# The first stages, the router's logits and the final sums of a two-layer mixture-of-experts kernel: order and division of work changed

**Profile.** How to read it: one execution, slowest core, us unless ns; L and a number is a source line. 1 busy time by engine, 2 the same in 40 slices (tenths; PEclk the granted TensorE clock), 3 DMA queues, 4 the chain that set the end, 5 groups by cost and what they waited for, 6 DMA issues and landing times.

```text
span 360.9 us, 8032 instructions
## 1 busy us (share of the span) xinstructions
PE 350.2 (97%) x2788; PEld 218.8 (61%) x2789; DVE 236.0 (65%) x595; ACT 165.8 (46%) x285; POOL 135.9 (38%) x220
## 2 busy tenths in 40 slices
PE   7998999999999999989999999999999999999996
PEld 2553544455455455547447777777777777766655
DVE  1357999967666762779987555565555555665596
ACT  1036384677577457544342233333433333324393
POOL 4000534863773674000002365555555555432000
PEclk9999999999999999999999999999999999999999
DMA  7994125244434521010002345345345443211963
GB/s 208 380 373 160 61 76 155 83 152 136 120 113 137 154 77 60 0 61 2 0 0 98 101 163 190 118 161 203 116 153 195 132 154 116 73 45 42 329 241 118
DMA packets 21962, 47.43 MB, mean 131 GB/s; under 512 B 3120, under 2 KB 12080, under 8 KB 21808
## 3 DMA queue, kind: packets, MB, share of 16 engines
q1 hardware_dynamic: 17760, 37.63, 30.5%
q0 software_dynamic: 3456, 9.44, 8.3%
q10 hardware_dynamic: 720, 0.02, 0.1%
HBM read 29.25 MB, written 8.91 MB: 106 GB/s over the span
## 4 chain that ended last, share of the span: by engine, by line
PE 77%; DVE 10%; DMA 4%; ACT 3%; issue 2%; SPq 1%; POOL 0%; DVEq 0%; POOLq 0%; ACTq 0%
PE bank L1115 55%; PE bank L1126 7%; PE bank L1283 4%; PE bank L1385 3%; PE bank L1139 3%; PE bank L1360 2%; DMA w1s<-results 2%; DVE x L833 2%; ACT w1s L615 2%; SPq L438 1%; DMA x<-wc 1%; ACT sil L626 1%; PE bank L1199 1%; DVE prod L1008 1%; DVE hs L691 1%
## 5 line engine op out<-in xcount | busy, mean ns | idle before, releaser
L492 POOL TENSOR_TENSOR w1s<-piece,w1s 128x170 f16<-128x170 f32 x128 | 61.6, 518 | 78.3 <-ACT piece L577 78.3
L1115 PE MATMUL bank<-w0s,hs 128*128 128x512 f16 x384 | 86.2, 380 | 1.2 <-DVE x L833 1.2
L833 DVE SCALAR_TENSOR_TENSOR x<-bank,coef,x 128x256 f32<-128x256 f32 x128 | 54.8, 477 | 19.4 <-PE bank L1115 19.1
L501 POOL DMA_INDIRECT rows<-token_store,row_in x36 | 35.0, 971 | 79.3 <-DVE row_in L953 47.0
L1115 PEld LDWEIGHTS bank<-w0s,hs 128*128 128x128 f16 x384 | 36.9, 98 | 43.9 <-DVE x L833 1.8
L1115 PE MATMUL bank<-hs,w1s 128*128 128x512 f16 x264 | 59.3, 380 | 0.9 <-DVE prod L1008 0.8
L1115 PE MATMUL bank<-w1s,rT 128*128 x336 | 54.5, 313 | 0.0
L507 POOL DMA_INDIRECT results<-yb,row_out x36 | 35.7, 991 | 35.9 <-ACT yb L664 35.9
L1115 PEld LDWEIGHTS bank<-hs,w1s 128*128 128x128 f16 x264 | 25.2, 98 | 30.2 <-DVE prod L1008 2.2
L658 ACT ACTIVATE ract<-prod 128x352 f16<-128x352 f32 x36 | 17.9, 496 | 53.9 <-DVE prod L1086 45.6
L1115 PEld LDWEIGHTS bank<-w1s,rT 128*128 128x128 f16 x336 | 31.7, 98 | 14.6
(11 more groups left out here) (175 smaller groups left out, 475.5 us busy)
## 6 DMA issues: line engine op xcount, KB each, us to landing
piece<-w SPq DMA_DIRECT2D x16, 680.0 KB, 3.9
xrow<-w1s SPq DMA_DIRECT2D x8, 704.0 KB
xrow<-w1s SPq DMA_DIRECT2D x8, 384.0 KB
w1s<-results SPq DMA_DIRECT2D x6, 512.0 KB, 7.5
x<-wc SPq DMA_DIRECT2D x4, 512.0 KB, 6.9
w1s<-xT SPq DMA_DIRECT2D x4, 512.0 KB, 11.0
w1s<-w SPq DMA_DIRECT2D x4, 512.0 KB, 9.4
token_store<-xrow SPq DMA_DIRECT2D x4, 512.0 KB, 3.1
```

What stands on the lines that cost most here:

```text
L492: ins = nc.gpsimd.tensor_tensor(w1s[:, LO, at], piece[:, i % 2, part], w1s[:, HI, at], ALU.subtract)
L501: pool.indirect_dma_start(rows[:, i % 2], None, token_store, bass.IndirectOffsetOnAxis(row_in[:, slot_tile(i):slot_tile(i) + 1], 0)).then_ ...
L833: nc.vector.scalar_tensor_tensor(x1[:, t], bank[(n + a) % 4][:, h * D:(h + 1) * D], coef[:, t, e:e + 1], x1[:, t], ALU.mult, ALU.add).then ...
L1115: mm = nc.tensor.matmul(out_ap, l, r, start=(i == 0), stop=(i == len(terms) - 1))
```

**Starting point.**

- time, median of 3 runs: 363.57 us (362.91 to 364.14)
- profiled execution: 362.66 us, span 360.9 us
- busy, share of the span: PE 97%, PEld 61%, DVE 65%, ACT 46%, POOL 38%
- DVE busy in 22 to 32, 32 to 42, 42 to 62 us: 8.06, 8.41, 19.20 us
- POOL busy in 22 to 32 us: 0.00 us
- one low part of a pair of expert weights on DVE (line 703, 128x1024): 1.21 to 1.36 us
- last `project0` matmuls: from 27.02 us, 3.68 us
- `down` of the third batch; last gate and up products; last `down`: from 330.88, 338.30 and 349.96 us

**Task.**

```python
def _L0_cond_ref(x, y, weight, mask, bias):
    masked_w = weight * mask[None, :, :]
    w_bot = jnp.einsum('bg,got->bot', y, masked_w)
    return jnp.einsum('bnt,bot->bno', x, w_bot) + bias

def _L0_ffn_ref(hidden_states, router_w, expert_weights):
    x = hidden_states.reshape(-1, H)
    logits = x @ router_w.T
    probs = jax.nn.softmax(logits, axis=-1)
    topk_vals, topk_idx = jax.lax.top_k(probs, K_TOP)
    topk_w = topk_vals / (topk_vals.sum(-1, keepdims=True) + 1e-06)
    expert_out = jnp.einsum('nh,eho->eno', x, expert_weights)
    ...
    out = ((combined + remap_bias) * weights).sum(axis=0)

def _L1_cond_ref(x, w, W_base, b_base, As, Bs):
    out = jnp.einsum('btc,oc->bto', x, W_base) + b_base
    h = jnp.einsum('btc,erc->bter', x, As)
    lora = jnp.einsum('bter,eor,be->bto', h, Bs, w)
    return out + lora * SCALING

def _L1_ffn_ref(hidden_states, gate_w, exp_gate, exp_up, exp_down, sh_gate, sh_up, sh_down):
    for i in range(sh_gate.shape[0]):      # 2 shared experts, all tokens
        shared = shared + _swiglu(x, sh_gate[i], sh_up[i], sh_down[i])
    probs = jax.nn.softmax(x @ gate_w, axis=-1)
    w, sel = jax.lax.top_k(probs, K)
    w = w / jnp.sum(w, axis=-1, keepdims=True)
    for e in range(exp_gate.shape[0]):     # 8 experts, weight 0 where not chosen
        routed = routed + Wte[:, e:e + 1] * _swiglu(x, exp_gate[e], exp_up[e], exp_down[e])
    return shared + routed

x = x + _L0_ffn_ref(_L0_cond_ref(x, cond_8, ...), ...)
x = x + _L1_ffn_ref(_L1_cond_ref(x, cond_8, ...), ...)
```

**Change tried.**

- The low parts of layer 0's expert weights move from DVE (one instruction of 128x1024 for a pair) to POOL (8 subtractions of 128x128 for a pair); ACT adds one scaling pass for each pair (`w0_scaled`).
- The high and low parts of the router's weights lie side by side, so a tile's logits are 4 matmuls with 16 columns in place of 6 with 8, and `take_logits` adds the two halves with a reduction in place of a copy.
- Layer 0's choice is made in three parts (4, 4 and 8 tiles) in place of two (4 and 12). The logits of the third and fourth batch come after the first and second pair of experts.
- The four `lora` products stand in rounds 1, 2, 4 and 6 in place of 0 to 3, the last two in another bank.
- The choice of layer 1 is divided over units 2 and 3, and the matmuls of `ranks` come after unit 5 in place of 4, `groups` and `jumps` with them. Only the third tile of the first `down` waits for them.
- Every load of gathered results has a semaphore of its own, and `combine(0)` stands inside the sums of the third batch.

```diff
@@ -107,7 +107,7 @@
         wls = sb("wls", [P, B, 2, KT, D], F16)
-        rs = sb("rs", [P, 2, 2, KT, E], F16)
+        rs = sb("rs", [P, 2, KT, 2, E], F16)
         rin = sb("rin", [P, 2, KT, E], F32)
@@ -298,9 +299,10 @@
         s_put = [sem(f"s_put{c}") for c in range(2)]
-        s_yg = [sem(f"s_yg{c}") for c in range(B)]
+        s_yg = [[sem(f"s_yg{c}{k}") for k in range(K_TOP)] for c in range(B)]
         SMALL = 16 * 5
-        PARTS = [slice(0, TPB), slice(TPB, NT)]
+        PARTS = [slice(0, TPB), slice(TPB, 2 * TPB), slice(2 * TPB, NT)]
+        LORA = {1: 0, 2: 1, 4: 2, 6: 3}
         ALL = slice(0, NT)
@@ -326,6 +328,10 @@
             return bank[(i + 4) % 6 if i < B * KT else 4 + i % 2]
+
+        def lora_bank(b):
+
+            return bank[7 if b < 2 else 4]
@@ -436,7 +442,7 @@
                     sp.dma_start(yg[c][:, k], results[at:at + S, :].rearrange("(t p) d -> p t d", p=P)
-                                 ).then_inc(s_yg[c], 16)
+                                 ).then_inc(s_yg[c][k], 16)
@@ -484,6 +490,15 @@
+            for j in range(PAIRS):
+                pool.wait_ge(sm["s_w0sc"], j + 1)
+                for k in range(KT):
+                    for n in range(PW // P):
+                        at = slice(j * PW + n * P, j * PW + (n + 1) * P)
+                        ins = nc.gpsimd.tensor_tensor(w0s[:, LO, k, at], w0_in[j][:, k, n * P:(n + 1) * P],
+                                                      w0s[:, HI, k, at], ALU.subtract)
+                ins.then_inc(sm["s_w0lo"], 1)
+
             for i in range(NP):
@@ -529,6 +544,10 @@
+            def w0_scaled(j):
+                act.wait_ge(sm["s_w0hi"], j + 1)
+                nc.scalar.activation(w0_in[j], w0_in[j], ACT.Copy, scale=SW).then_inc(sm["s_w0sc"], 1)
+
@@ -539,7 +558,7 @@
             act.wait_ge(sm["s_small"], SMALL)
-            nc.scalar.activation(rs[:, :, HI], rin[:], ACT.Copy, scale=SW).then_inc(sm["s_rsp"], 1)
+            nc.scalar.activation(rs[:, :, :, HI], rin[:], ACT.Copy, scale=SW).then_inc(sm["s_rsp"], 1)
@@ -548,12 +567,16 @@
             h_hi(0, 1)
+            w0_scaled(0)
+            w0_hi(1)
             exps(0, PARTS[0], 1.0 / (SH0 * SW))
+            w0_scaled(1)
             h_hi(0, 2)
-            w0_hi(1)
+            w0_hi(2)
+            w0_scaled(2)
             h_hi(0, 3)
-            w0_hi(2)
             w0_hi(3)
+            w0_scaled(3)
             act.wait_ge(s_x1[0], 16)
@@ -581,15 +604,15 @@
             for m in range(TWO):
-                if m == 1:
-                    exps(1, PARTS[1], 1.0 / (SH0 * SW))
+                if m in (1, 3):
+                    exps((m + 1) // 2, PARTS[(m + 1) // 2], 1.0 / (SH0 * SW))
                 if m >= 3 and m % 2 == 1:
...
                     tr_hi(m - 1)
-                if m < B:
-                    wl_hi(m)
+                if m in LORA:
+                    wl_hi(LORA[m])
                 if m == 0:
@@ -598,6 +621,8 @@
                     act.wait_ge(sm["s_r0"], 2)
+                if m == 3:
+                    act.wait_ge(sm["s_r0"], 3)
                 if m + 1 < TWO:
@@ -608,7 +633,7 @@
                 c, k = SCALED[o] // K_TOP, SCALED[o] % K_TOP
-                act.wait_ge(s_yg[c], 16 * K_TOP)
+                act.wait_ge(s_yg[c][k], 16)
                 act.wait_ge(sm["s_w1"], 1)
@@ -718,10 +737,9 @@
             dve.wait_ge(sm["s_rsp"], 1)
-            nc.vector.scalar_tensor_tensor(rs[:, :, LO].rearrange("p a k e -> p a (k e)"),
-                                           rin[:].rearrange("p a k e -> p a (k e)"), SW,
-                                           rs[:, :, HI].rearrange("p a k e -> p a (k e)"),
-                                           ALU.mult, ALU.subtract).then_inc(sm["s_rsp"], 1)
+            parts = rs[:].rearrange("p l k a e -> p (l k) a e")
+            nc.vector.scalar_tensor_tensor(parts[:, :, LO], rin[:].rearrange("p l k e -> p (l k) e"), SW,
+                                           parts[:, :, HI], ALU.mult, ALU.subtract).then_inc(sm["s_rsp"], 1)
             masked(2)
@@ -772,21 +790,18 @@
             def take_logits(layer, part, tiles):
-                dve.wait_ge(sm["s_log"], 5 if layer else 2 * part + 1)
-                at = bank[6 + layer][:, tiles.start * E:tiles.stop * E].rearrange("p (t e) -> p t e", e=E)
-                ins = nc.vector.tensor_copy(lg[:, tiles], at)
-                ins.then_inc(sm["s_lg"], 1)
-                dve.wait_ge(sm["s_lg"], 2 * layer + part + 1)
+                dve.wait_ge(sm["s_log"], 5 if layer else part + 1)
+                at = bank[6 + layer][:, 2 * tiles.start * E:2 * tiles.stop * E].rearrange("p (t a e) -> p t e a", a=2, e=E)
+                nc.vector.tensor_reduce(lg[:, tiles], at, AX.X, ALU.add).then_inc(sm["s_lg"], 1)
+                dve.wait_ge(sm["s_lg"], 3 * layer + part + 1)
...
             h_lo(0, 1)
-            w0_lo(0)
             largest(PARTS[0])
...
             h_lo(0, 2)
-            w0_lo(1)
@@ -802,18 +817,14 @@
                 dve.wait_ge(sm["s_lora"], b + 1)
-                nc.vector.scalar_tensor_tensor(wl[:, b % 2], wb_in[:], SWC, bank[7][:], ALU.mult,
+                nc.vector.scalar_tensor_tensor(wl[:, b % 2], wb_in[:], SWC, lora_bank(b)[:], ALU.mult,
                                                ALU.add).then_inc(sm["s_wlf"], 1)
-                if b + 1 < B:
-                    lora_scaled(b + 1)
...
-            dve.wait_ge(sm["s_lw"], 48)
-            lora_scaled(0)
             for m in range(TWO):
@@ -835,28 +846,34 @@
                         h_lo(0, 3)
-                        w0_lo(2)
-                    if m == 0 and j == 1:
-                        w0_lo(3)
-                    if m == 1 and j == 2:
-                        shares0(1, PARTS[1])
+                    if m == 0 and j == 2:
+                        dve.wait_ge(sm["s_lw"], 48)
+                        lora_scaled(0)
+                        lora_scaled(1)
+                    if m == 1 and j == 0:
+                        take_logits(0, 2, PARTS[2])
+                    if m in (1, 3) and j == 2 - m // 2:
+                        shares0((m + 1) // 2, PARTS[(m + 1) // 2])
                     if j == 0 and m >= 3 and m % 2 == 1:
                         h_lo(1, (m - 3) // 2)
-                    if j == 1 and m < B:
-                        wl_sum(m)
+                    if j == 1 and m in LORA:
+                        wl_sum(LORA[m])
                     if j == 2 and m >= 1:
                         tr_lo(m - 1)
-                if m < B:
-                    wl_lo(m)
+                if m in LORA:
+                    wl_lo(LORA[m])
+                if m in (3, 5):
+                    lora_scaled((m + 1) // 2)
                 if m == 0:
                     take_logits(0, 1, PARTS[1])
-                    largest(PARTS[1])
-                    second(PARTS[1])
+                if m in (0, 2):
+                    largest(PARTS[m // 2 + 1])
+                    second(PARTS[m // 2 + 1])
...
                 if s == TILES - 5:
-                    dve.wait_ge(sm["s_exp"], 3)
+                    dve.wait_ge(sm["s_exp"], 4)
                     link(nc.vector.tensor_tensor(t1[:], oh1[:], oh2[:], ALU.add))
@@ -984,7 +1001,7 @@
                     dve.wait_ge(sm["s_w1"], 1)
-                    dve.wait_ge(s_yg[c], 16 * K_TOP)
+                    dve.wait_ge(s_yg[c][k], 16)
                     for q in part:
@@ -1038,22 +1055,27 @@
                                                    ALU.mult, ALU.add).then_inc(sm["s_acc"], 1)
+                    if c == 2 and q == 1:
+                        combine(0, range(TPB // 2))
+                    if c == 2 and q == 2:
+                        combine(0, range(TPB // 2, TPB))
             tr_lo(TWO - 1)
-            between = {5: lambda: jumps(0), 6: lambda: slots(0), 7: lambda: hot_tiles(0, 0), 8: lambda: hot_lanes(7),
+            def chosen():
+
+                second(ALL)
+                nc.vector.tensor_copy(sel16[:, NT:], t1[:]).then_inc(sm["s_sel"], 1)
+
+            between = {2: lambda: take_logits(1, 0, ALL), 3: chosen, 5: groups, 6: lambda: slots(0), 7: lambda: hot_tiles(0, 0), 8: lambda: hot_lanes(7),
                        9: lambda: hot_tiles(0, 1), 10: lambda: hot_tiles(1), 11: lambda: hot_tiles(2, 0),
...
                 if i == 2:
-                    take_logits(1, 0, ALL)
                     largest(ALL)
-                    second(ALL)
-                    nc.vector.tensor_copy(sel16[:, NT:], t1[:]).then_inc(sm["s_sel"], 1)
-                if i == 4:
-                    groups()
                 if i == 5:
+                    jumps(0)
                     jumps(1)
@@ -1102,8 +1124,7 @@
                 if i == 3 * ST:
-                    for n in range(FIRST_SUM):
-                        combine(n)
+                    combine(1)
             for n in range(FIRST_SUM + B * ST - 3 * ST - 1, B * K_TOP):
@@ -1160,9 +1181,9 @@
```

(32 more changed lines are left out.)

**Estimate beforehand.** The prediction took TensorE to bound the kernel nearly everywhere. Its terms, 1.6 + 0.6 + 1.2 + 1.2 = 4.6 us, brought 363.57 down to 359.0 us, range 357.2 to 361.5 us.

**After the run.** Change in run time: -1.7%.

The changed kernel took 357.69 us in the median of four runs (357.06 to 358.49), the kernel before 363.24 us (four runs, 362.51 to 364.14). The ratio is 0.9833, with a 95% interval of 0.9802 to 0.9864: 5.6 us by the medians, 6.1 us by the ratio. The profiled execution took 357.63 us, with a span of 355.9 us, against 362.66 and 360.9 us before. So these two profiles are 5.0 us apart, less than the medians.

What follows compares the result with a forecast made beforehand.

Steps and rivals of the forecast that it cites:

- the first wait: Before layer 0's experts: TensorE's wait for a low part closes as the logits move behind the first expert pair, 1.6 us.
- The logits: A third of each batch's 24 logit matmuls goes, 0.2 us a batch over six to eight batches, 1.2 us.
- The waits behind the sums in the first rounds: Layer 0's first rounds: 0.6 of 1.2 us goes; VectorE loses four passes but gains a third part of the choice.
- Layer 1's choice: Waits of 0.7 and 0.8 us fall away, 1.5 us less about 0.3 us for a late product: 1.2 us.
- The final sums: At the end, VectorE's last four sums start at 356.89 us behind combines left as they are; nothing counted.
- GpSimd, the risk named: Layer 0's low parts: about 3.7 us per eight subtractions; if 20 us in all, about 365 us; chance of slower 0.05.

**Why the prediction came out too small.**

The forecast was 359.0 us, a fall of 4.6 us; measured were 357.69 us and a fall of 5.6 us by the medians, 6.1 us by the ratio. The direction held, and the time lies inside the stated range of 357.2 to 361.5 us, near its lower end. The size was too small. The step that failed is the price of the first wait: it was priced at its own 1.6 us, and the clock that fell behind it was put at nothing. This left out about 0.7 us. The logits, counted as 1.2 us where 1.6 us went, were the other term too small.

**The main cause.** The kernel became faster because TensorE, which is busy 97% of the span, stopped waiting for VectorE at the start of layer 0's experts and around layer 1's choice, and has fewer matmuls for the logits. With one part of the change made alone on the kernel before, layer 0's stage brought 3.1 us (363.58 to 360.46), the logits with 16 columns 2.2 us (to 361.36), and the choice of layer 1 1.6 us (to 361.94). By the ratios they bring 0.67, 0.66 and 0.37%, together 1.70%, and the whole change brings 1.67%; the final sums alone brought 0.18%, which is not clear of 0. By the ratios the parts add up, within intervals of 0.2 to 0.3% on each; the medians of the three add to 7.0 us, more than the whole. Much of layer 0's share hangs on one place. With only the logits of the third batch put back ahead of the first expert products, the changed kernel took 361.82 us instead of 357.69.

**The first wait: its length right, a second price left out.** The prediction said that 1.6 us of waiting ahead of the experts closes and is worth 1.6 us. It closed. But it had a second price that the one profile before didn't show, as its clock stood at 1.00. In the profile of the kernel with the choice of layer 1 changed alone, the same wait of 1.62 us was followed by a granted clock of 0.50 (1.2 GHz), and 24 matmuls took 7.03 us instead of 5.34. An execution with such a fall has a mean clock of 0.993 to 0.995 in its record, and the kernel before has it in 33 of 56 runs: their median is 363.92 us, that of the other 23 is 362.75, that of all 56 is 363.45. So the fall costs the kernel before about 0.7 us in its median (363.45 - 362.75), an estimate that takes the two groups to differ in nothing else. It comes on top of the 5.0 us by which the two profiles differ. In the traces the groups do differ: the falls behind 1.62 us came in executions that had begun the projections 1.8 to 1.9 us earlier than the kernel before did in its profile, so part of the price may be hidden. Five kernels had the logits of the third batch moved behind the first pair of experts, and none of their 31 runs shows the fall; with the move undone it is back in 10 of 11. The Trainium skill's page "TensorE: Matmul & The Clock Gate" (section "What's actually happening") says that a gate sets the array's clock by how busy the array has lately been, with 1.2 GHz for an idle one. These traces agree where the clock fell, to 0.50 behind the wait; behind 1.62 and 1.86 us in two other profiles it stayed at 1.00.

**The waits behind the sums in the first rounds** were taken as 1.2 us, half of it to go. In the two profiles they fell from 1.2 to 0.2 us. In exchange a wait of 0.5 us appeared in round 3, where VectorE's third part of the choice and ScalarE behind it make a row copy late, and 0.2 us in round 1. The net is 0.3 us against the 0.6 that was counted.

**The logits: too small a term.** The prediction counted 0.2 us for six to eight batches and put down 1.2 us, which is the value for six. The price of one was right (24 matmuls 0.62 us, 16 matmuls 0.42 us from start to start), and all eight count: busy time fell by 1.6 us. The logits alone took 2.2 us off the median. How much of the 0.6 us beyond 1.6 belongs to the clock is not shown: only 2 of its 7 runs had the fall, against 12 of the 17 runs of the kernel before beside it, although the new logits leave the wait there.

**Layer 1's choice** was predicted at 1.5 us of waits less 0.3 us for a late product, 1.2 us. Alone it measured 1.3 to 1.6 us. In the traces the first `down` gained 2.0 us on the end of layer 0 (0.2 us of it logits), and 0.3 us went back before the table of tokens, so 1.5 us stayed. This term held within 0.3 us.

**The final sums** were predicted to bring nothing, as the combines were said to stay as they are. That reason was not so: the change moves the first of them into the sums of the third batch. The amount was nearly right: from the third `down` to the last four sums the profiles show 25.84 us in place of 26.01, and with the final sums as before, the changed kernel took 356.98 us against 357.69.

**GpSimd, the risk named.** The price of the low parts was estimated at 3.7 us a pair and feared at 5. The subtractions took 12.81 us for four pairs, 3.2 us each, ended at 36.9 us, and no matmul waited for them. The move to GpSimd was not a gain that the medians show either: with the low parts back on VectorE the kernel took 357.76 us. One reason stands in the traces. While GpSimd subtracts, VectorE's small operations with two inputs in SBUF are slower. VectorE's timeline before (start, us, instruction):

```profile
25.83 0.18 DVE L738 TENSOR_REDUCE st<-lg 128x4 f32<-128x32 f32 x1
26.04 0.19 DVE L739 TENSOR_TENSOR t<-lg,st 128x32 f32<-128x32 f32 x1
26.27 0.19 DVE L740 TENSOR_TENSOR t<-t,rank_e 128x32 f32<-128x32 f32 x1
```

and the same three operations after:

```profile
24.42 0.18 DVE L756 TENSOR_REDUCE st<-lg 128x4 f32<-128x32 f32 x1
24.63 0.33 DVE L757 TENSOR_TENSOR t<-lg,st 128x32 f32<-128x32 f32 x1
24.99 0.35 DVE L758 TENSOR_TENSOR t<-t,rank_e 128x32 f32<-128x32 f32 x1
```

The reduction stays at 0.18 us, the operations with two inputs go from 0.19 to 0.33 and 0.35. With the subtractions back on VectorE, the first of the two takes 0.19 us again:

```profile
25.47 0.19 DVE L746 TENSOR_TENSOR t<-lg,st 128x32 f32<-128x32 f32 x1
```

The third batch's low part came at 32.75 us in the changed kernel, in place of 32.26, although 1.2 us of work had left VectorE's list ahead of it. From taking the first logits to that low part VectorE needed 9.9 us in the changed kernel, and 9.1 us, with this work among it, both in the kernel before and in the changed kernel with the low parts back on VectorE. The Trainium skill's page "SBUF — State Buffer" (section "Who interferes with whom") says that a VectorE instruction with two SBUF inputs contends with a GpSimd instruction that reads SBUF, and a reduction does not. These rows agree.

**What to carry to other kernels.**

A wait of TensorE costs its own length, and it may cost the clock behind it. Before pricing one from a single profile, look at the mean granted clock in the record of every run. Here it was 1.0 in some runs and 0.995 in others, which was a second price for one and the same wait, and closing the wait removed both. Put short work that depends on a late value behind long work that doesn't, but then check whether the engine that makes the value has room; the logits moved alone, without the room that the rest of the change made, brought 1.1 us, while undoing the move in the changed kernel cost 4.1 us.

**What the runs showed of the hardware that was not expected.**

- TensorE's clock fell to half after an idle time of only 1.62 us in two profiles and stayed at 1.00 after 1.62 and 1.86 us in two others. By the mean clock of its records the kernel before has such a fall in 33 of 56 runs; the kernel whose profile shows a wait of 2.62 us has it in 10 of 11. The first 24 expert matmuls then took 7.03 us instead of 5.34. That the falls of the runs without a trace lie in this place is inferred from their going and coming with the move of the logits.
- The first matmuls ran at two paces: the 128 that mix the weights took 9.32 us without a break in the kernel before, and 1.93 + 5.39 us in the kernel with the choice of layer 1 changed alone, at a granted clock that reads 1.00 in both. So the projections began between 13.4 and 15.3 us in the profiles. In that second execution the early start of 1.9 us was lost again, 1.7 us of it to the fallen clock, and layer 0 ended at 138.24 us, as in the profile of the kernel before.
- Operations of VectorE on 32 columns took up to 0.47 us beside subtractions on GpSimd, in place of 0.19, which is one reason why work taken off VectorE gave back less than its own length.
